# An early-fusion transformer block on one core: value rows projected once and spread by transfers, and the softmax scaling moved one unit later

## The chip, the cores and the metric

The kernel runs on one core of a Trainium2 chip. The time is device microseconds of one execution. The kernel before was timed three times (1350.53, 1351.06 and 1357.54 us; median 1351.06 us), and one more execution was taken with the hardware profiler on. TensorE is PE in the profile, VectorE is DVE, ScalarE is ACT, GpSimd is POOL, and SyncE, which here only issues transfers, is SP.

## The reference

For 32 images, patches are turned into 196 tokens of width 128, 77 text tokens are appended (273 tokens in all), and one attention layer and one mixture-of-experts layer follow. Cut to what matters here:

```
h = concat([patches(x) @ w_tok.T + b, txt], axis=1)          # 32 x 273 x 128
a = layernorm(h)
q, k, v = heads((a @ w_qkv.T + b_qkv))                       # 8 heads of 16
q, k = rope2d(q), rope2d(k)
logits = mix_heads(q @ k.T * scale, w_pre)                   # heads mixed before the softmax
attn   = mix_heads(softmax(logits), w_post)                  # and once more behind it
h = h + (attn @ v) @ w_out.T + b_out
y = layernorm(h)                                             # the block's norm
y = layernorm(y) * ln_g + ln_b                               # the expert layer's own norm
p = softmax(y @ Wg); best two experts e of 8, with shares c
o = sum over the two: c * (gelu(y @ W1[e] + b1[e]) @ W2[e] + b2[e])
out = h + layernorm(x + o) * out_g + out_b                   # x: the expert layer's input
```

Both head mixings are folded into matrix products. The first scales the query rows by w_pre for each output head (the tile qs). The second scales the value rows by w_post (the tile VP), so that one accumulation over all heads gives the attention output.

## The kernel before

Everything is written by hand: each engine has its own program, and semaphores join them. An engine runs its instructions strictly in the order in which they are written, and so does each queue of transfers.

The work has three stages. In the first, the images go through attention, norm, gate and routing, and each token's row is scattered to a list in memory for each of its two experts. In the second, 76 tiles of 256 rows go through the experts. In the third, each image is put together and written out. The change touches the first stage, and of the others only a load.

The first stage is a software pipeline of steps. In step i, an engine works on several images at once: the scores of image i, the first norm and the projections of image i+1, the token products of image i+2, the second norm and the gate of image i-2, and the routing of image i-3. A step has 9 units, u = 0 to 8. A unit takes two blocks of 128 score rows (4 heads by 32 tokens) against all 273 tokens:

- PE: `scores` writes two score blocks to PS, for which there are two places that alternate; it waits until the exponentials of the unit before last have read theirs. `weighted` does two products of the attention output (turned by VP, summed in a bank of their own over a whole image).
- DVE: `row_max` (nmax from PS), `row_sums` (rsum, the reciprocal of the sums), `turn` (a transpose of E in blocks of 32 into `turned`).
- ACT: `exps` (E from PS and nmax, with the sums), `scaled` (E by rsum, in place), and `q_scale`, 8 of them in a step, for the query rows of qs.

The rest of a step's work is put between these by `if u == ...` in each engine's `step`. For the values, `normedT` copies the transposed tokens xnT into SBUF four times over (1,152 columns), and `vproj` multiplies them in three parts of three blocks, so that each of the 4 heads of a group gets its own copy of the projected rows in PSUM. `values` then weights each part by w_post into VP for both head groups. The second norm is done in two scales: `normed2` makes y, `xhat` makes xr from y, and POOL's `norm2` and `kept2` work out the scales with three small chains that have one power each. SP issues, in each step, the write of H1, two swaps of rope halves (`swapped`), the text load and the image load, each behind a wait.

E has three buffers (EB = 3). `scaled` and `row_sums` stand one unit behind the exponentials, and `turn` two:

```
# DVE                                     # ACT
row_sums(u - 1)   # waits for exps(u-1)   scaled(u - 1)   # waits for row_sums(u-1)
row_max(u)                                q_scale(...)
turn(u - 2)                               exps(u)         # waits for row_max(u)
... the step's other work                 ... the step's other work
```

Of the kernel before, what the change touches and what calls it, by code (L numbers as in the profile page):

```python
# [25 lines left out]
B, C, IMG, P16 = 32, 3, 224, 16  # L26
HP = IMG // P16
TXT, D, NH, DH = 77, 128, 8, 16
NE, FH = 8, 512
# [14 lines left out]
EB = 3  # L44
# [39 lines left out]
def early_fusion_kernel(nc, x, txt, w_tok, w_qkv, small_in, w1, b2, w2, rope, tail, tiota,  # L84
# [5 lines left out]
    with ctx:  # L90
# [26 lines left out]
        b2c = sb("b2c", [128, NE * D])  # L117
# [21 lines left out]
        xnT = sb("xnT", [D, NB, HR, KB])  # L139
# [12 lines left out]
        E = sb("E", [128, EB, 2, NPAD])  # L152
        bvs = sb("bvs", [D, 2])
# [4 lines left out]
        nr2 = sb("nr2", [R, 2, NT])  # L158
        kept = sb("kept", [R, B, 2, NT])
        nm2 = sb("nm2", [R, NT])  # L160
        tv2 = sb("tv2", [R, 3, NT])
        rr2 = sb("rr2", [R, NT])
        y2 = sb("y2", [R, NT, D])
# [48 lines left out]
        def parts(buf, count, size, at=0):  # L212
# [20 lines left out]
        names = """tok_weights qkv_weights small_weights w1_loaded w2_loaded setup_gpsimd w1_hi bv_sum bv_cols bv_ps bout_sb  # L233
            weights_rounded b1_ps b1_kept x0 x1 txt_loaded kept_h swap_q swap_k
            tok_ps xnT_ps q_ps k_ps v_ps h0 bn1 bn2 bn3 stats1 stats2 stats3 rstd1 rstd1_steps xn xnT_sb hb sin_q sin_k
            rope_q rope_k q_sb k_sb q_scaled vp scores_ps max exp recip probs probsT av_ps attn_sb proj_ps h1
            rstd2 kept_norm rstd2_steps y2 xhat x2T_ps x2T_sb gate_ps gate_sb top8 logit_gap gap_exp choice_steps masks both
# [80 lines left out]
        def _(sp):  # L318
# [41 lines left out]


            sp.wait_ge(S["w2_loaded"], 64)
# [49 lines left out]
        def _(pool):  # L412
            g_ = nc.gpsimd
            g_.memset(H0[:], 0.0).then_inc(S["setup_gpsimd"], 1)
            g_.memset(E[:], 0.0).then_inc(S["setup_gpsimd"], 1)
            g_.memset(oT[:], 0.0).then_inc(S["setup_gpsimd"], 1)
            g_.memset(mhalf[:], -0.5)
# [45 lines left out]
            def norm2(b):  # L463
# [6 lines left out]
                g_.tensor_tensor(tv2[:, 0], mv2[:, :, 1], epsT[:], ALU.add).then_inc(st, 1)  # L470
                pool.wait_ge(st, 6 * b + 1)
                g_.tensor_tensor(nr2[:, 0], tv2[:, 0], mhalf[:], ALU.pow).then_inc(st, 1)
                pool.wait_ge(st, 6 * b + 2)
                g_.tensor_tensor(nm2[:], mv2[:, :, 0], nr2[:, 0], ALU.mult)
                g_.tensor_tensor(tv2[:, 1], mv2[:, :, 1], nr2[:, 0], ALU.mult).then_inc(st, 1)
                pool.wait_ge(st, 6 * b + 3)
                g_.tensor_tensor(nr2[:, 1], nm2[:], mone[:], ALU.mult).then_inc(S["rstd2"], 1)

            def kept2(b):

                st = S["rstd2_steps"]
# [903 lines left out]
```

## Time and profile before

| | |
|---|---|
| time, median of 3 runs | 1351.06 us |
| time of the profiled execution | 1348.94 us |
| its span, first to last instruction | 1347.0 us |
| busy: PE, DVE, ACT, POOL | 1165.0, 985.2, 999.3, 782.7 us |
| exponentials of the first stage, first to last start | 31.7 to 910.4 us |

The first stage takes some 930 us of the span, in 32 steps. The rows below are from a stretch of 300 us in its middle. "Busy" is the time in which an engine runs an instruction; "idle before" is the time it stood still just ahead of one, with the instruction that ended the wait. Matrix products are pipelined, and a float32 product counts as two instructions.

### The profile page before, as it was taken

How to read it: one execution, taken by the hardware profiler on the slowest of the kernel's cores; microseconds unless marked ns; L12 is line 12 of the kernel's file. 1: busy time of each engine (PE TensorE's matmuls, PEld its weight loads, DVE VectorE, ACT ScalarE, POOL GpSimd, SP SyncE). 2: the span in 40 equal slices, each digit the busy share in tenths (PEclk: the TensorE clock that was granted, in tenths of full speed). 3: DMA queues.
4: the chain of work that ended last, by engine and by line, in shares of the span. 5: the costliest groups of instructions: out<-in, count | busy, mean ns of one | idle time of the engine just before them, and what ended most of it. 6: DMA issues, size and time to landing. Idle time of an engine off the chain costs nothing.

```text
span 1347.0 us, 29403 instructions
## 1 busy us (share of the span) xinstructions
PE 1165.0 (86%) x7082; PEld 984.4 (73%) x7083; DVE 985.2 (73%) x3131; ACT 999.3 (74%) x2880; POOL 782.7 (58%) x1585
## 2 busy tenths in 40 slices
PE   5888999899989999899989999984499999997774
PEld 4777777777777777777777777763499999995321
DVE  3778788888888888878888888863466666664665
ACT  1588888888888888888888888883255555553776
POOL 2113655665566665665566565667466666665766
PEclk8899999999999999999999999987699999998998
DMA  7111211112111211112111211100322222222663
GB/s 274 29 35 40 60 52 50 47 49 63 46 51 47 64 45 47 47 48 62 46 51 47 64 47 32 30 22 28 87 82 76 81 77 80 81 82 78 185 183 108
DMA packets 79436, 91.72 MB, mean 68 GB/s; under 512 B 13252, under 2 KB 69695, under 8 KB 78994
## 3 DMA queue, kind: packets, MB, share of 16 engines
q1 hardware_dynamic: 67504, 66.48, 17.4%
q0 software_dynamic: 11008, 19.06, 4.6%
q10 hardware_dynamic: 866, 5.55, 1.1%
q8 instruction: 20, 0.33, 0.1%
q14 instruction: 38, 0.31, 0.1%
HBM read 51.94 MB, written 30.64 MB: 61 GB/s over the span
## 4 chain that ended last, share of the span: by engine, by line
PE 49%; DVE 24%; issue 11%; ACT 8%; POOL 6%; DMA 2%; DVEq 1%; SPq 0%; ACTq 0%; POOLq 0%
PE PS L1133 10%; PE PS L1281 10%; PE PS L1150 7%; DVE turned L844 6%; PE PS L1082 6%; DVE bst L774 3%; PE PS L1268 3%; PE PS L1269 3%; PE PS L1270 3%; DVE nmax L832 2%; DVE VP L820 2%; ACT E L635 2%; PE PS L1115 2%; ACT qs L625 2%; PE PS L1256 1%
## 5 line engine op out<-in xcount | busy, mean ns | idle before, releaser
L1133 PE MATMUL PS<-kT,qs 128*128 128x273 f32 x1152 | 324.0, 404 | 58.7 <-ACT qs L625 54.2
L644 ACT ACTIVATE E<-E,rsum 128x273 f32<-128x273 f32 x576 | 269.0, 515 | 106.8 <-DVE rsum L827 106.6
L1150 PE MATMUL PS<-turned,VP 128*128 128x273 f32 x1152 | 315.8, 397 | 8.4 <-ACT oT L653 3.0
L1133 PEld LDWEIGHTS PS<-kT,qs 128*128 128x128 f32 x1152 | 206.5, 192 | 98.1 <-issue 49.3
L635 ACT ACTIVATE E<-PS,nmax 128x273 f32<-128x273 f32 x576 | 270.0, 473 | 5.0 <-DVE nmax L832 4.6
L1150 PEld LDWEIGHTS PS<-turned,VP 128*128 128x128 f32 x1152 | 217.1, 191 | 65.3 <-DVE VP L820 11.2
L832 DVE TENSOR_REDUCE nmax<-PS 128x2 f32<-128x546 f32 x288 | 206.2, 716 | 25.7 <-PE PS L1133 23.4
L544 POOL DMA_INDIRECT dram_routed<-xr,slu x192 | 190.8, 994 | 55.4 <-issue 55.4
L844 DVE STREAM_TRANSPOSE turned<-E 128x576 f32<-128x576 f32 x288 | 221.4, 769 | 0.0
L585 POOL DMA_INDIRECT dram_results<-arena,du x152 | 156.7, 1031 | 63.3 <-issue 62.3
L1281 PE MATMUL PS<-w2s,VP 128*128 x1216 | 147.7, 275 | 0.0
L734 ACT ACTIVATE VP<-PS,b1f 128x256 f32<-128x256 f32 x304 | 119.2, 474 | 33.8 <-PE PS L1270 33.8
L1281 PEld LDWEIGHTS PS<-w2s,VP 128*128 128x128 f32 x1216 | 142.2, 192 | 0.0
L625 ACT ACTIVATE qs<-qT,small 128x288 f32<-128x288 f32 x256 | 132.9, 521 | 8.7 <-POOL qT L454 8.7
L820 DVE TENSOR_TENSOR VP<-PS,small 128x768 f32<-128x768 f32 x96 | 91.3, 951 | 28.9 <-PE PS L1115 28.9
L635 ACT ACTIVATION_READ_ACCUMULATOR E<-PS,nmax 128x1 f32 x576 | 111.1, 193 | 0.0
L827 DVE RECIPROCAL rsum<-esum 128x2 f32<-128x2 f32 x288 | 44.5, 155 | 89.9 <-ACT E L635 89.7
L1082 PEld LDWEIGHTS PS<-wtok,arena 128*98 128x98 f32 x768 | 97.9, 171 | 12.0 <-issue 1.3
L725 ACT CAST rounded<-PS 128x256 fp32r<-128x256 f32 x76 | 28.3, 372 | 104.4 <-PE PS L1256 104.4
L1082 PE MATMUL PS<-wtok,arena 128*98 128x128 f32 x768 | 102.8, 280 | 0.3 <-DVE rc L812 0.2
L1268 PE MATMUL PS<-rounded 128*128 128x256 f32 x304 | 92.9, 305 | 0.2 <-issue 0.2
L495 POOL TENSOR_TENSOR ed<-ed,one 98x3 f32<-98x3 f32 x32 | 6.2, 193 | 143.8 <-ACT ed L690 143.8
(156 smaller groups left out, 2159.6 us busy)
## 6 DMA issues: line engine op xcount, KB each, us to landing
arena<-in_x SPq DMA_DIRECT2D x32, 588.0 KB, 3.8
arena<-dram_routed SPq DMA_DIRECT2D x76, 144.0 KB, 2.4
swapped<-rsn SPq DMA_DIRECT2D x128, 72.0 KB, 2.0
turned<-dram_results SPq DMA_DIRECT2D x32, 196.0 KB
dram_h<-H SPq DMA_DIRECT2D x32, 147.0 KB
w1hl<-dram_h SPq DMA_DIRECT2D x32, 147.0 KB
out<-VP SPq DMA_DIRECT2D x32, 98.0 KB
dram_routed<-xr,slu POOLq DMA_INDIRECT x192, 2.4
```

The source lines that it names most:

```text
L544: g_.indirect_dma_start(out=routed, out_offset=bass.IndirectOffsetOnAxis(ap=slu[0:rows, par, k, t:t + 1], axis=0), in_=xr[0:rows, par, t, ...
L585: g_.indirect_dma_start(out=results.rearrange("n (k d) -> (n k) d", k=2), out_offset=bass.IndirectOffsetOnAxis(ap=du[:, u, h, :], axis=0), ...
L625: nc.scalar.activation(qs[:, g // HR, :, g % HR, :], qT[:].rearrange("p (b n) -> p b n", b=NB), ACT.Copy, scale=wpre[:, g:g + 1]).then_inc ...
L635: nc.scalar.activation(E[:, u % EB, t, 0:N], PS[:, 2 * ((par + u) % 2) + t, 0:N], ACT.Exp, bias=nmax[:, u, t:t + 1], accum_out=esum[:, u, ...
L644: last = nc.scalar.activation(rows, rows, ACT.Copy, scale=rsum[:, u, t:t + 1])
L832: v.tensor_reduce(nmax[:, u], PS[:, b0:b0 + 2, 0:N], AX.X, ALU.max, negate=True).then_inc(S["max"], 1)
L844: v.transpose(to, E[:, u % EB]).then_inc(S["probsT"], 1)
L1082: last = mm(PS[0:R, MA, t * D:(t + 1) * D], xt[:, p, q, t * R:(t + 1) * R], wtok[:, q, :], start=(q == 0), stop=(q == QP - 1))
L1133: last = mm(PS[:, 2 * ((par + u) % 2) + t, 0:N], qs[:, g, block].rearrange("p a n -> p (a n)"), kT[:, par, 0:N], start=True, stop=True)
L1150: last = mm(PS[:, ACC, 0:N], VP[:, par, m // NB, m % NB, :], TA[:, par, m // NB, m % NB, 0:N], start=(m == 0), stop=(m == 2 * NB - 1))
L1268: mm(o, whi[:, cols], xhi[:, u % 2], start=True, stop=False)
L1281: last = mm(o, GT[:, u % 2, c, h * 128:(h + 1) * 128], w2s[:, bass.ds(e * FH + c * D, D)], start=(c == 0), stop=(c == FC - 1))
```

## The change

The values are projected once for each token: xnT holds its 288 columns once, `vproj` is one part of three products of 96 rows, and ACT's new `kept_values` copies the 96 x 384 result from PSUM to `vsb`. SP's new `spread_values` issues 12 transfers from `vsb` to `spread`, which copy the rows to the four heads' partitions. DVE (`values_low`, head group 0, in two pieces) and POOL (`values_high`, head group 1, in three) then weight them into VP from SBUF.

The second norm becomes one scale: POOL's `norm2` works out both powers in one instruction over six columns, ACT's `normed2` is gone, and `xhat` reads H1 itself.

`scaled` now stands two units behind the exponentials, `turn` three, and E has six buffers. On DVE, `row_max` and `turn` come ahead of `row_sums`. Much of the other work is moved to other units: `normedT` ahead of `exps`, the token products to units 3 to 5, `proj` to unit 8, `top` from unit 0 of the next step to unit 7, `gap_exp` to unit 8, and POOL's scatters to units 5 to 8. The expert bias b2 shares its place with `spread` and is loaded by SP behind the first stage.

```diff
-EB = 3
+EB = 6
+VT = NB // 3
...
-        b2c = sb("b2c", [128, NE * D])
+        spread = sb("spread", [128, NB * D])
+        vrep = spread[:].rearrange("p (b d) -> p b d", b=NB)
+        b2c = spread[:, 0:NE * D]
...
-        xnT = sb("xnT", [D, NB, HR, KB])
+        xnT = sb("xnT", [D, NPAD])
...
+            def spread_values(j):
+
+                sp.wait_ge(S["v_sb"], j + 1)
+                sp.wait_ge(S["vp_low"], j + 1)
+                sp.wait_ge(S["vp_high"], j + 1)
+                for n in range(VT):
+                    for a in range(HR):
+                        sp.dma_start(vrep[a * KB:(a + 1) * KB].rearrange("p (r n) d -> p r n d", n=VT)[:, :, n],
+                                     vsb[n * KB:(n + 1) * KB]).then_inc(S["swap_v"], 16)
+
             def step(i, par):
+                if here(i):
+                    spread_values(i)
...
+                g_.tensor_tensor(nm2[:], mv2[:, :, 0], mone[:], ALU.mult)
+                g_.tensor_tensor(tv2[:, 0], mv2[:, :, 1], epsT[:], ALU.add)
+                g_.tensor_scalar(tv2[:, 1], mv2[:, :, 1], 1.0 + EPS, EPS * EPS, ALU.mult, ALU.add).then_inc(st, 1)
+                pool.wait_ge(st, 2 * b + 1)
+                g_.tensor_tensor(nr2[:, 0:2], tv2[:], mhalf[:].unsqueeze(1).broadcast_to([R, 2, NT]), ALU.pow
+                                 ).then_inc(st, 1)
+                pool.wait_ge(st, 2 * b + 2)
+                g_.tensor_tensor(nr2[:, 2:4], nr2[:, 0:2], nm2[:].unsqueeze(1).broadcast_to([R, 2, NT]), ALU.mult
+                                 ).then_inc(S["rstd2"], 1)
...
+            def values_high(b, par, r):
+
+                pool.wait_ge(S["swap_v"], 16 * VT * HR * (b + 1))
+                if not below(b, 2):
+                    pool.wait_ge(S["av_ps"], NU * (b - 1))
+                done = g_.tensor_tensor(VP[:, par, 1, 3 * r:3 * r + 3], vrep[:, 3 * r:3 * r + 3],
+                                        wpost[:, 1].unsqueeze(1).broadcast_to([128, 3, D]), ALU.mult)
...
-                nc.scalar.copy(xnT[:], PS[:, MA, 0:NPAD].rearrange("p (b n) -> p b n", b=NB).unsqueeze(2).broadcast_to(
-                    [D, NB, HR, KB])).then_inc(S["xnT_sb"], 1)
+                    act.wait_ge(S["v_ps"], b)
+                nc.scalar.copy(xnT[:], PS[:, MA, 0:NPAD]).then_inc(S["xnT_sb"], 1)
+
+            def kept_values(b):
+                act.wait_ge(S["v_ps"], b + 1)
+                if not below(b, 1):
+                    act.wait_ge(S["swap_v"], 16 * VT * HR * b)
+                nc.scalar.copy(vsb[:], PS[0:VT * KB, MC, 0:3 * D].rearrange("p (r d) -> p r d", r=3)
+                               ).then_inc(S["v_sb"], 1)
...
-                    last = nc.scalar.activation(xr[:, par, t, 0:D], y2[:, t, :], ACT.Copy, scale=rr2[:, t:t + 1])
+                    last = nc.scalar.activation(xr[:, par, t, 0:D], H1[:, t, :], ACT.Identity, bias=nr2[:, 3, t:t + 1],
+                                                scale=nr2[:, 1, t:t + 1])
...
-                    j, before = done_before(i, u, 1)
+                    j, before = done_before(i, u, 2)
                     if here(j):
-                        scaled(j, before)
...
-                v.tensor_tensor(VP[:, par, :, 3 * r:3 * r + 3],
-                                PS[:, MC, 0:3 * D].rearrange("p (b d) -> p b d", b=3).unsqueeze(1).broadcast_to(
-                                    [128, NG, 3, D]),
-                                wpost.unsqueeze(2).broadcast_to([128, NG, 3, D]), ALU.mult).then_inc(S["vp"], 1)
+                    dve.wait_ge(S["av_ps"], NU * (b - 1))
+                done = v.tensor_tensor(VP[:, par, 0, first:last], vrep[:, first:last],
+                                       wpost[:, 0].unsqueeze(1).broadcast_to([128, last - first, D]), ALU.mult)
...
-                for n in range(3):
-                    last = mm(PS[:, MC, n * D:(n + 1) * D], xnT[:, 3 * r + n].rearrange("p a n -> p (a n)"),
+                for r in range(3):
+                    last = mm(PS[0:VT * KB, MC, r * D:(r + 1) * D], xnT[:, r * VT * KB:(r + 1) * VT * KB],
                               wqkv[:, 2 * D:3 * D], start=True, stop=True)
...
                 if n == 0:
                     pe.wait_ge(S["probsT"], NU * i + NU // 2 + 1)
-                    pe.wait_ge(S["vp"], 3 * i + 3)
+                    pe.wait_ge(S["vp_low"], i + 2)
```

Three places show what moves. The first is ACT's program from `exps` of unit 2 to `exps` of unit 4. E is the exponentials' tile; the row that reads PS is `exps`, the one that reads E is `scaled`. Before:

```order
L635 ACTIVATE E,esum<-PS,nmax 128x273 x2
L675 ACTIVATE y<-H,nr 98x128 x3
L644 ACTIVATE E<-E,rsum 128x273 x2
L635 ACTIVATE E,esum<-PS,nmax 128x273 x2
L685 ACTIVATE xr<-y,rr 98x128 x3
```

And of the change, from `scaled` ahead of unit 2's `exps` on:

```order
L665 ACTIVATE E<-E,rsum 128x273 x2
L646 ACTIVATE qs<-qT,small 128x9x32 x2
L656 ACTIVATE E,esum<-PS,nmax 128x273 x2
L665 ACTIVATE E<-E,rsum 128x273 x2
L702 ACTIVATE xr<-H,nr 98x128 x3
L656 ACTIVATE E,esum<-PS,nmax 128x273 x2
```

The y rows are gone, the xr rows stand ahead of unit 3's `exps` rather than behind unit 4's, and each `scaled` (L665) now works on the exponentials of two units earlier rather than of the unit just ahead of it.

The second place is DVE's program in units 8 and 0, with the semaphores that each row waits for. Before, from `row_sums` on:

```order
L827 RECIPROCAL rsum<-esum 128x2 [waits exp]
L832 TENSOR_REDUCE nmax<-PS 128x2 [waits scores_ps]
L844 STREAM_TRANSPOSE turned<-E 128x2x9x32 [waits av_ps,probs]
L799 TENSOR_SCALAR xn<-H,mv,rs 98x128 [waits xnT_ps,rstd1]
L799 TENSOR_SCALAR xn<-H,mv,rs 98x128 x2
L820 TENSOR_TENSOR VP<-PS,small 128x2x384 [waits av_ps,v_ps]
L859 COPY gl<-PS 98x24 [waits gate_ps]
L827 RECIPROCAL rsum<-esum 128x2 [waits exp]
```

And of the change, the same units:

```order
L854 TENSOR_REDUCE nmax<-PS 128x2 [waits scores_ps]
L866 STREAM_TRANSPOSE turned<-E 128x2x9x32 [waits av_ps,probs]
L849 RECIPROCAL rsum<-esum 128x2 [waits exp]
L821 TENSOR_SCALAR xn<-H,mv,rs 98x128 [waits xnT_ps,rstd1]
L821 TENSOR_SCALAR xn<-H,mv,rs 98x128 x2
L901 CAST ixf<-ix 98x3x2 [waits choice_steps]
L903 TENSOR_TENSOR eq<-small,ixf 98x48 [waits choice_steps]
L910 TENSOR_TENSOR mk<-eq,small 98x48 [waits slots,choice_steps]
L854 TENSOR_REDUCE nmax<-PS 128x2 [waits scores_ps]
```

The reciprocal, which stood behind all the other work of the unit before and ahead of the maximum, now stands behind its own unit's maximum and transpose and ahead of the other work. The weighting of the values (VP) has left this place.

The third place is SP's program, one step. Before, all of it:

```order
L350 DMA dram_h<-H 98x384
L344 DMA swapped<-rsn 64x288 x2
L332 DMA H<-in_txt 77x128
L344 DMA swapped<-rsn 64x288 x2
L324 DMA arena<-in_x 128x1176
```

And of the change, up to the second swap:

```order
L355 DMA spread<-vsb 32x3x128 x12
L364 DMA dram_h<-H 98x384
L346 DMA swapped<-rsn 64x288 x2
L334 DMA H<-in_txt 77x128
L346 DMA swapped<-rsn 64x288 x2
```

Twelve transfers stand at the head of each step, and the five others keep their order behind them.

## Rows read from the trace of the kernel before

**Rows 1.** Busy time by stretch (us, with instruction counts), granted clock, DMA share, GB/s.

```profile
200.00:500.00 300.00, 273.99 (x1550) 229.38 (x1549) 250.46 (x766) 263.05 (x787) 182.38 (x405) 1.00 0.18 52
500.00:800.00 300.00, 273.95 (x1556) 229.48 (x1556) 250.67 (x763) 263.88 (x788) 184.04 (x407) 1.00 0.18 51
...
940.00:960.00 20.00, 0.66 (x6) 0.57 (x6) 9.12 (x35) 1.22 (x2) 14.61 (x27) 0.50 0.34 96
```

**Rows 2.** Groups of instructions, 500 to 800 us: busy, mean ns | idle before.

```profile
L644 ACT ACTIVATE E<-E,rsum 128x273 f32<-128x273 f32 x198 | 92.4, 515 | 33.1 <-DVE rsum L827 32.9
...
L675 ACT ACTIVATE y<-H,nr 98x128 f32<-98x128 f32 x33 | 13.9, 484 | 0.7
L659 ACT COPY xnT<-PS 128x1152 f32<-128x1152 f32 x11 | 12.2, 1105 | 0.0
...
L685 ACT ACTIVATE xr<-y,rr 98x128 f32<-98x128 f32 x33 | 10.8, 391 | 2.1 <-POOL rr L486 1.4
...
L653 ACT COPY oT<-PS 128x273 f32<-128x273 f32 x11 | 4.2, 378 | 0.0
```

**Rows 3.** Who waited for whom, 500 to 800 us: total us, times, longest.

```profile
POOL ed L495 <- ACT ed L690: 50.6, 11, 4.6
ACT E L644 <- DVE rsum L827: 32.9, 55, 0.8
POOL rs L435 <- DVE mv L779: 32.1, 11, 3.1
DVE rsum L827 <- ACT E L635: 28.6, 33, 1.5
...
PE PS L1133 <- ACT qs L625: 19.0, 22, 1.5
```

**Rows 4.** The chain of waits, 618 to 650 us: start, length, what.

```profile
626.95 0.92 PE PS L1133 x4
627.88 0.92 PE PS L1150 x4
...
632.39 0.67 PE PS L1115 x6
...
640.29 0.07 DVE rsum L827
...
644.61 1.02 ACT E L635 x4
```

**Rows 5.** Instructions in order of time at 640 us, ACT's wait in brackets.

```profile
640.21 0.15 DVE L827 RECIPROCAL rsum<-esum 128x2 f32<-128x2 f32 x1
...
640.40 0.94 ACT L644 ACTIVATE E<-E,rsum 128x273 f32<-128x273 f32 x2 [0.82 <-DVE rsum L827]
```

**Rows 6.** Groups of DVE and POOL, 500 to 800 us.

```profile
L544 POOL DMA_INDIRECT dram_routed<-xr,slu x66 | 65.4, 991 | 20.1 <-issue 20.1
...
L820 DVE TENSOR_TENSOR VP<-PS,small 128x768 f32<-128x768 f32 x33 | 31.4, 952 | 9.2 <-PE PS L1115 9.2
...
L446 POOL TENSOR_TENSOR HB<-H,small 98x384 f32<-98x384 f32 x11 | 11.0, 1002 | 0.6
...
L486 POOL TENSOR_TENSOR rr<-tv,mhalf 98x3 f32<-98x3 f32 x11 | 9.5, 860 | 0.9
...
L888 DVE TENSOR_TENSOR mk<-eq,small 98x48 f32<-98x48 f32 x11 | 2.3, 210 | 0.4
...
L482 POOL TENSOR_TENSOR tv<-tv,nr 98x3 f32<-98x3 f32 x11 | 2.2, 196 | 0.0
```

**Rows 7.** SP's swap line: issue ns min/median/max, then us to landing.

```profile
L344 SPq DMA_DIRECT2D swapped<-rsn x128: 461/561/713, 20.1 to 873.8; - x128
...
DMA to landing us min/median/max: 1.9/2.0/5.2
```

**Rows 8.** DVE's normed rows over the run: ns min/median/max, first and last start.

```profile
L799 DVE TENSOR_SCALAR xn<-H,mv,rs x96: 310/341/1022, 15.3 to 858.3; 98x128 f32<-98x128 f32 x96
```

**Rows 9.** Instructions in order of time at 28.6 us, both engines.

```profile
28.60 1.00 POOL L446 TENSOR_TENSOR HB<-H,small 98x384 f32<-98x384 f32 x1
28.66 1.53 DVE L799 TENSOR_SCALAR xn<-H,mv,rs 98x128 f32<-98x128 f32 x3 [1.49 <-POOL rs L437]
```

**Rows 10.** The exponentials' line over the whole run: ns, first and last start.

```profile
L635 ACT ACTIVATE E<-PS,nmax x576: 465/472/499, 31.7 to 910.4; 128x273 f32<-128x273 f32 x192
```

More of the change, by code:

```diff
@@ L534, in place, with scatter @@
                 g_.tensor_copy(slu[:, par], sl[:, :, :, 0]).then_inc(S["slots"], 1)
-            def scatter(j, par, k):
-                if k == 0:
+            def scatter(j, par, first, count):
+                if first == 0:
                     pool.wait_ge(S["slots"], j + 1)
@@ L541, in scatter @@
                     carry_wait(par)
-                for t in range(NT):
+                for k, t in [divmod(n, NT) for n in range(first, first + count)]:
                     rows = R if t < 2 else TXT
@@ L668, in x2_T, with xhat @@
                                      ).then_inc(S["x2T_sb"], 1)
-            def normed2(j):
+            def xhat(j, par):
                 act.wait_ge(S["rstd2"], j + 1)
-                if not below(j, 1):
-                    act.wait_ge(S["xhat"], j)
-                for t in range(NT):
-                    last = nc.scalar.activation(y2[:, t, :], H1[:, t, :], ACT.Identity, bias=nr2[:, 1, t:t + 1],
-                                                scale=nr2[:, 0, t:t + 1])
-                last.then_inc(S["y2"], 1)
-            def xhat(j, par):
-                act.wait_ge(S["y2"], j + 1)
-                act.wait_ge(S["rstd2_steps"], 6 * j + 6)
                 if not below(j, 2):
@@ L693, in step @@
                 for u in range(NU):
[L694 removed]
+                    if u == 1 and here(i + 1):
+                        normedT(i + 1)
+                    if u == 8 and here(i - 1):
                         attn_out(i - 1)
[L696 removed]
+                    j, before = done_before(i, u, 2)
                     if here(j):
[L698 to L699 removed]
+                        scaled(j, par if u >= 2 else 1 - par, before)
+                    if u < 3 and here(i):
                         q_scale(i, HR + u)
[L701 to L702 removed]
+                    if u == 2 and here(i):
+                        q_scale(i, HR + 3)
+                    if u == 3 and here(i - 2):
+                        xhat(i - 2, par)
+                    if u in (5, 6) and here(i + 1):
+                        q_scale(i + 1, u - 5)
+                    if u in (6, 7) and here(i + 1):
+                        q_scale(i + 1, u - 4)
+                    if u == 5 and here(i - 2):
+                        x2_T(i - 2)
+                    if u == 8 and here(i + 1):
+                        kept_values(i + 1)
+                    if u == 8 and here(i - 2):
+                        gap_exp(i - 2)
                     if here(i):
                         exps(i, par, u)
[L705 to L714 removed]
             steps(step)(act)
@@ L916, in step @@
                 for u in range(NU):
+                    if here(i):
+                        row_max(i, par, u)
+                    j, before = done_before(i, u, 3)
+                    if here(j):
+                        turn(j, par if u >= 3 else 1 - par, before)
                     j, before = done_before(i, u, 1)
@@ L931, in step @@
                         rope_mul(i + 1, 0)
-                    if u == 2 and here(i):
-                        values(i, par, 2)
+                    if u == 3 and here(i + 1):
+                        rope_mul(i + 1, 1)
                     if u == 3 and here(i - 3):
```

177 lines of the change are left out of this document (71 added, 106 removed).

## The prediction

> **What bounds the kernel now.** I read the busy time by stretch first. It shows a flat middle: the two stretches of 300 us from 200 us on agree within 1% for every engine, the granted clock is 1.00, and no engine is full [rows 1]. 11 images pass in 300 us (the xnT copy runs 11 times [rows 2]), so a step takes 27.3 us. In a step PE is busy 273.95 / 11 = 24.9 us, ACT 24.0, DVE 22.8 and POOL 16.7.
>
> Then I read ACT's groups and the list of waits. ACT is busy for 263.9 us of the 300 and stands idle for 33.1 us ahead of one line, `scaled`, waiting for the reciprocal [rows 2, 3]. Together that is 297 us: ACT either works or waits for DVE's reciprocal. The wait is 3.0 us in a step. So the pace is that of ACT with this wait in it, and PE follows: its largest wait on ACT is for the last scaled query rows, 19.0 us in 300 [rows 3].
>
> The chain of waits and the order of time say why the reciprocal is late. It takes 0.15 us itself, but DVE runs in order, and at 640.21 it came behind the norm and the weighting of values; `scaled` had then waited 0.82 us [rows 4, 5]. In turn DVE waited for the exponentials in front of the reciprocal (28.6 us in 300 [rows 3]), with the next maximum queued behind it. Two engines pass one token to and fro, and any other work on either lengthens the round.
>
> **The change, part by part**, for one step.
>
> *Scaling one unit later.* `scaled(u-2)` needs a reciprocal that DVE makes in unit u-1, behind that unit's maximum and transpose and ahead of its other work; ACT meanwhile runs `exps(u-1)`, 1.02 us for the pair [rows 4]. I take the 3.0 us wait as gone. It could come back in part if DVE falls behind by more than such a pair. What is late next is `exps`, which still waits for the maximum; behind it on ACT stands everything else. A maximum needs only scores, and scores need only the exponentials of two units earlier, so one unit of slack remains. Six E buffers cover the longer life of a block: `exps(u)` waits for `turn(u-6)`, which was three units ago.
>
> *Work taken off ACT.* The xnT copy shrinks from 1,152 columns (1.105 us) to 288; the nearest row is the oT copy of 273 columns, 0.378 us [rows 2]: -0.73. The three y rows go: 13.9 / 11 = -1.26. The three xr rows become of the y rows' form: 1.26 in place of 10.8 / 11 = 0.98: +0.28. The new copy of 384 columns lies on the line between 0.378 us for 273 and 1.105 us for 1,152: +0.47. ACT then works 24.0 - 1.24 = 22.8 us in a step.
>
> *Work taken off PE.* The 18 instructions of `vproj` become 6. Six take 0.67 us in the chain [rows 4], so 12 fewer are -1.34. PE then works 24.9 - 1.3 = 23.6 us. Where PE pauses, busy time also counts the tail of the last product, which the next would have covered; with fewer pauses some of it goes. In the chain a unit's scores and `weighted` follow each other at 0.92 us each [rows 4], 16.6 us of a step. For the range I put the floor at 23.0, and take 23.6.
>
> *DVE.* Three weightings of 768 columns go (3 x 0.952 = 2.86). In their place come one of 384 and one of 768 columns from SBUF. No row has this form at this size; 48 columns from SBUF took 0.210 us and 768 from PSUM 0.952 us [rows 6], so 384 take about 0.56: together 1.5. DVE: 22.8 - 1.4 = 21.4 us.
>
> *POOL.* Three weightings of 384 columns come; the nearest row is 1.002 us [rows 6]: +3.0. The norm loses one of two powers (0.86) and a few steps of 0.2 us. Its remaining power has six columns where the row has three: between 0.86 (nothing more) and 1.53 (0.86 plus the 0.67 by which a power exceeds a multiply of 0.196). So the norm saves 0.5 to 1.3. The gaps ahead of the scatters are 20.1 / 11 = 1.8 us that POOL can't use [rows 6]. POOL is taken up for 16.7 + 1.8 + 3.0 - (0.5 to 1.3) = 20.2 to 21.0 us: now close to the others, but below PE. Its long waits of today, for `gap_exp` and for the statistics (50.6 and 32.1 us in 300 [rows 3]), are the slack this is paid from.
>
> *SP.* Twelve transfers of 48 KB. A swap of 72 KB took 0.56 us to issue (0.46 to 0.71) and 2.0 us to land [rows 7]. The twelve issue in 5.5 to 8.5 us and have landed by 7.5 to 10.5 us behind `kept_values`, which ACT runs in unit 8. DVE asks for them in unit 4: four units of 24.0 / 9 = 2.7 us and a unit's exponentials later, 11.7 us. I cost them at nothing; units 0 to 3 are the cover, 1.2 us at the slow end. Behind them on SP stand the H1 write, the swaps and the image load. The first swap is asked for in unit 2, some 7 us in, and is needed by ACT's `q_scale` in unit 5: hidden.
>
> *New waits on PE.* `weighted` of unit 8 now waits for `attn_out` of the same unit, which on ACT follows unit 7's `exps`; behind it stand `proj` and the next step's scores. `queries` wait for `normedT`, which follows unit 0's `exps`. Each costs between nothing and what PE is ahead of ACT, at most a pair of exponentials and the copy (1.02 + 0.38 [rows 2, 4]). I take 0.4 in all, since PE is then the fullest engine and not far ahead.
>
> *The rest.* The other moves change order, not work. The first image's start and the last images' way through the routing stay: there POOL is busy (14.61 of 20 us at 940 [rows 1]), with work that the change shortens by under 1 us an image. Stages two and three are untouched; b2 is loaded under that routing.
>
> **Sum.** PE's 23.6 and 0.4 of waits give 24.0 us for a step, 3.3 less than 27.3. The exponentials start from 31.7 to 910.4 us [rows 10]: 32 steps, of which the first is filled by weight preparation, so I count 31. 31 x 3.3 = 102 us, and 1348.94 - 102 = 1247 us. The profiled execution's 1348.94 us is 2 us under the median of the runs, 0.2%, so I make no correction. With a step of 23.0 it would be 1348.9 - 133 = 1216; at 24.6, which leaves 1.0 us of waits, 1265.
>
> **The rivals.**
>
> *A shared port.* At 28.66 us DVE's norm rows, which take 0.34 us each, took 1.53 for three, with one of 1.02, while POOL's 1.00 us addition ran from 28.60 [rows 8, 9]. So a POOL operation can hold up a DVE operation. The new weightings on the two engines stand in neighbouring units. Two on DVE held for 1.0 us each make DVE 23.4; three on POOL held for 0.96 each make it 23.9; with the waits they pass on, a step of 24.6 to 25.7 and 1265 to 1299 us. Against it: over the run those rows have a median of 341 ns [rows 8], so it is not the rule today. The Trainium skill, "SBUF — State Buffer", section "SBUF: two separate sides", has the pair shared by GpSimd and VectorE as an exclusive lock held for a whole instruction, taken also by a VectorE operation with two SBUF inputs, which the new weightings are and the old, with one input in PSUM, were not. By that rule the hold-up is to be expected wherever the two meet.
>
> *The spread too slow* (the slower side). Its place is DVE's unit 4. The twelve have 11.7 - 2.0 = 9.7 us to issue, 0.81 us each; beyond that DVE waits, and with it the maximum, ACT and PE. The gain is gone at 0.81 + 3.3 / 12 = 1.08 us each. If they ran one behind another at 2.0 us, 24 us and the three units of weighting until SP may begin again make a step of about 32: 1348.9 + 31 x 4.7 = 1495 us. For it: only pairs of transfers were seen so close together. Against it: the second of a pair lands in the same 2.0 us [rows 7]. The Trainium skill, "DMA: Bandwidth & Descriptors", section "Bandwidth", calls transfers under 64 KB descriptor-dominated, and these have 48.
>
> *No change.* The wait on the reciprocal turns into one on the maximum. As ACT's own work falls to 22.8 us, that wait would have to grow from 3.0 to 4.5 us for a step of 27.3 again: 1345 to 1355 us. Against it: on DVE no wait for the exponentials of the unit just ahead stands in front of the maximum any more.
>
> **How the numbers follow.** The forecast (1216 to 1265, most likely 1247) 0.64; the port 0.24; under 1216 by better filling 0.02; no change 0.04; the spread too slow 0.06, of which most ends above the old time. The range takes the forecast and the port without its last few us: 1220 to 1292. A measurement of this kernel tells 0.5% (7 us) from no change; faster 0.90, same 0.04, slower 0.06.
>
> **What would show it.** Right: a step of about 24 us; ACT's wait ahead of `scaled` near zero; PE over 95% busy between 200 and 800 us; xnT at about 0.38 us; the 12 transfers issued in 7 us. Wrong: DVE idle ahead of VP (spread too slow); VP rows on DVE or POOL of uneven length up to 2 us (port); ACT idle ahead of `exps` for 3 us in a step (no change); POOL without idle time (then its weightings or its power cost more than I take).

## The result and the profile after

| | before | after |
|---|---|---|
| median of the runs, us | 1350.80 (4 runs) | 1223.58 (4 runs, 1222.33 to 1224.57) |
| profiled execution: time, span | 1348.94, 1347.0 | 1224.57, 1222.6 |
| ratio, 95% interval | | 0.9054 [0.9015, 0.9092] |

The change takes 127 us, 9.5%. In a later comparison (last experiment) the same kernel had a median of 1229.78 us and a ratio of 0.9097 [0.9062, 0.9133].

The two stretches of [rows 1], now after the change: busy PE, weight loads, DVE, ACT, POOL, then granted clock, DMA share and GB/s.

```profile
200.00:500.00 300.00, 294.50 (x1645) 245.08 (x1644) 273.79 (x866) 281.56 (x886) 252.50 (x474) 1.00 0.32 84
500.00:800.00 300.00, 289.84 (x1583) 238.82 (x1583) 268.63 (x852) 275.87 (x868) 254.62 (x474) 1.00 0.29 75
```

PE is 98% busy in the first stretch, against 91%; in the second the last steps run out. POOL has risen from 16.7 to 252.50 / 12.63 = 20.0 us a step (12.63 steps pass in 300 us, below): the three weightings that it took over.

The oT copy runs once in each step, so its first and last start in a stretch give the step. First before, from 200 to 700 us (ns min/median/max, first and last start):

```profile
L653 ACT COPY oT<-PS x18: 377/378/379, 222.1 to 688.7; 128x273 f32<-128x273 f32 x18
```

And after, there and over the whole run:

```profile
L674 ACT COPY oT<-PS x21: 383/385/386, 220.3 to 695.2; 128x273 f32<-128x273 f32 x21
L674 ACT COPY oT<-PS x32: 383/385/416, 79.5 to 802.4; 128x273 f32<-128x273 f32 x32
```

In the middle a step took (688.7 - 222.1) / 17 = 27.45 us and takes (695.2 - 220.3) / 20 = 23.75 us. Over the run the oT copy doesn't compare, since `attn_out` stands one unit later on ACT after the change (unit 8, before it unit 7). The exponentials keep their place. Here is their line over the run, to be held against [rows 10], and their first row of the second step, before (L635) and after (L656):

```profile
L656 ACT ACTIVATE E<-PS,nmax x576: 469/491/532, 29.7 to 787.7; 128x273 f32<-128x273 f32 x192
```

```profile
66.81 0.47 ACT L635 ACTIVATE E<-PS,nmax 128x273 f32<-128x273 f32 x1
...
60.01 0.49 ACT L656 ACTIVATE E<-PS,nmax 128x273 f32<-128x273 f32 x1 [1.08 <-DVE nmax L854]
```

The spans differ by 124.4 us. Of these, 66.8 - 60.0 = 6.8 us were won by the start of the second step, (910.4 - 66.8) - (787.7 - 60.0) = 115.9 in the 31 steps from there to the last exponentials (but for a last unit), and (1347.0 - 910.4) - (1222.6 - 787.7) = 1.7 behind them.

The list of waits from 300 to 600 us, 12 or 13 steps, answers to [rows 3]:

```profile
POOL dram_routed L564 <- issue: 18.7, 74, 0.3
ACT E L656 <- DVE nmax L854: 17.9, 37, 0.8
DVE nmax L854 <- PE PS L1151: 17.9, 29, 1.1
...
PE PS L1169 <- ACT oT L674: 2.9, 12, 0.2
...
PE PS L1121 <- ACT xnT L680: 2.0, 6, 0.4
```

ACT's wait for the reciprocal, 32.9 us before, is no longer there; POOL's for `gap_exp` and the statistics (50.6 and 32.1 us) have left the head of the list as well. ACT now waits for the maximum, 17.9 us, and DVE's maximum waits for PE's scores, 17.9 us as well: both stand behind PE. PE itself waits little, and for the two copies that the prediction named: 2.9 + 2.0 us in 12.6 steps, 0.4 us a step.

The groups of the same stretch, with the lines that the change added or made smaller (busy us, mean ns | idle before); they answer to [rows 2, 6]:

```profile
L506 POOL TENSOR_TENSOR VP<-spread,small 128x384 f32<-128x384 f32 x38 | 38.1, 1004 | 0.5
L491 POOL TENSOR_TENSOR nr<-tv,mhalf 98x6 f32<-98x6 f32 x13 | 17.6, 1353 | 1.1
L702 ACT ACTIVATE xr<-H,nr 98x128 f32<-98x128 f32 x39 | 16.5, 500 | 0.0
L447 POOL TENSOR_TENSOR holdp<-epsT 98x1 f32<-98x1 f32 x26 | 15.2, 584 | 2.6 <-POOL sl L548 2.6
L842 DVE TENSOR_TENSOR VP<-spread,small 128x768 f32<-128x768 f32 x13 | 13.8, 1065 | 0.0
L892 DVE TENSOR_TENSOR dl<-m 98x3 f32<-98x3 f32 x12 | 7.9, 658 | 0.4
L842 DVE TENSOR_TENSOR VP<-spread,small 128x384 f32<-128x384 f32 x13 | 7.2, 555 | 0.0
L686 ACT COPY vsb<-PS 96x384 f32<-96x384 f32 x12 | 5.6, 467 | 0.0
L680 ACT COPY xnT<-PS 128x288 f32<-128x288 f32 x12 | 4.8, 396 | 0.0
```

The line of the spread over the run, then the twelve transfers of one step in the order of time, with rows of DVE and POOL ahead of them:

```profile
L355 SPq DMA_DIRECT2D spread<-vsb x384: 591/599/1467, 27.4 to 773.6; - x192
```

```profile
404.75 1.16 DVE L842 TENSOR_TENSOR VP<-spread,small 128x768 f32<-128x768 f32 x1
...
405.04 0.92 POOL L447 TENSOR_TENSOR holdp<-epsT 98x1 f32<-98x1 f32 x1
...
410.66 0.99 POOL L506 TENSOR_TENSOR VP<-spread,small 128x384 f32<-128x384 f32 x1
...
410.92 0.76 DVE L892 TENSOR_TENSOR dl<-m 98x3 f32<-98x3 f32 x1
...
411.75 0.47 ACT L686 COPY vsb<-PS 96x384 f32<-96x384 f32 x1
...
412.25 7.74 SPq L355 DMA_DIRECT2D spread<-vsb  x12
```

The transfers begin when vsb's copy ends at 412.22, take 0.60 us each to issue, and the last is out at 420.0. DVE has no idle time ahead of either VP group, so nobody waits for them. In the same rows a three-column subtraction on DVE (dl) starts 0.26 us after a POOL weighting and ends 0.03 us after it, and a one-column operation on POOL (holdp) starts 0.29 us after a DVE weighting and ends 0.05 us after it: both are held up.

### The profile page after: what moved, and what is told of

Read it like the earlier page. It is cut to its first block, busy times and chain, and to the rows that moved or that the text cites. A ratio compares the mean times of both kernels' runs of the same rounds, so it can differ in the third digit from the quotient of the medians.

```text
span 1222.6 us, 28860 instructions
## 1 busy us (share of the span) xinstructions
PE 1106.3 (90%) x6698; PEld 930.8 (76%) x6699; DVE 943.2 (77%) x3099; ACT 942.3 (77%) x2816; POOL 885.4 (72%) x1585
## 4 chain that ended last, share of the span: by engine, by line
PE 62%; DVE 15%; POOL 8%; issue 7%; ACT 5%; DMA 2%; DVEq 1%; SPq 0%; POOLq 0%; ACTq 0%
PE PS L1151 14%; PE PS L1169 13%; PE PS L1296 11%; PE PS L1103 7%; DVE turned L866 3%; PE PS L1283 3%; PE PS L1285 3%; PE PS L1284 3%; DVE nmax L854 3%; DVE bst L796 3%; POOL dram_routed L564 2%; ACT E L656 2%; PE PS L1121 2%; ACT w2s L769 2%; PE PS L1271 1%
## 5 line engine op out<-in xcount | busy, mean ns | idle before, releaser
L1151 PE MATMUL PS<-kT,qs 128*128 128x273 f32 x1152 | 320.4, 401 | 7.7 <-ACT E L656 5.8
L656 ACT ACTIVATE E<-PS,nmax 128x273 f32<-128x273 f32 x576 | 277.2, 493 | 54.9 <-DVE nmax L854 53.7
L665 ACT ACTIVATE E<-E,rsum 128x273 f32<-128x273 f32 x576 | 272.9, 534 | 0.1
L564 POOL DMA_INDIRECT dram_routed<-xr,slu x192 | 194.5, 1013 | 49.4 <-issue 49.4
L1151 PEld LDWEIGHTS PS<-kT,qs 128*128 128x128 f32 x1152 | 200.1, 191 | 37.0 <-ACT E L656 7.1
L656 ACT ACTIVATION_READ_ACCUMULATOR E<-PS,nmax 128x1 f32 x576 | 120.2, 209 | 0.0
L506 POOL TENSOR_TENSOR VP<-spread,small 128x384 f32<-128x384 f32 x96 | 98.0, 1023 | 1.1
L1283 PE MATMUL PS<-rounded 128*128 128x256 f32 x304 | 92.8, 305 | 0.0
L1049 DVE TENSOR_TENSOR arena<-PS,spread 128x256 f32<-128x256 f32 x76 | 32.3, 425 | 70.4 <-PE PS L1296 70.4
L1285 PE MATMUL PS<-rounded 128*128 128x256 f32 x304 | 86.0, 283 | 0.0
```

The lines of the kernel that those rows point to most:

```text
L564: g_.indirect_dma_start(out=routed, out_offset=bass.IndirectOffsetOnAxis(ap=slu[0:rows, par, k, t:t + 1], axis=0), in_=xr[0:rows, par, t, ...
L656: nc.scalar.activation(E[:, (par * NU + u) % EB, t, 0:N], PS[:, 2 * ((par + u) % 2) + t, 0:N], ACT.Exp, bias=nmax[:, u, t:t + 1], accum_ou ...
L665: last = nc.scalar.activation(rows, rows, ACT.Copy, scale=rsum[:, u, t:t + 1])
L1151: last = mm(PS[:, 2 * ((par + u) % 2) + t, 0:N], qs[:, g, block].rearrange("p a n -> p (a n)"), kT[:, par, 0:N], start=True, stop=True)
L1283: mm(o, whi[:, cols], xhi[:, u % 2], start=True, stop=False)
```

## The experiments

The theory: two limits went. ACT's wait for the reciprocal went with the lag, and the products, rows and copies went that PE and ACT would otherwise have stood at; PE's products, with its waits, now set the pace. Its rivals: the lag alone is the gain; ACT, or the round from ACT over DVE to PE, still sets the pace; the shared port or the spread holds the new step up.

### The lag alone

The kernel before, with `scaled`, `turn` and `weighted` one unit later, six E buffers and DVE's new order; b2 moves into a free part of VP to make room. Values and second norm stay as before.

```diff
-EB = 3
+EB = 6
...
-                    j, before = done_before(i, u, 1)
+                    j, before = done_before(i, u, 2)
                     if here(j):
-                        scaled(j, before)
+                        scaled(j, par if u >= 2 else 1 - par, before)
...
-                    if u >= 7 and here(i):
-                        weighted(i, par, u - 7)
-                    if u < 7 and here(i - 1):
-                        weighted(i - 1, 1 - par, u + 2)
+                    if u == 8 and here(i):
+                        weighted(i, par, 0)
+                    if u < 8 and here(i - 1):
+                        weighted(i - 1, 1 - par, u + 1)
```

> The kernel before with one part of the change alone: six E buffers, scaled two units behind the exponentials, turn three, row_max and turn ahead of row_sums on DVE, and the attention products one unit later (b2 loaded behind the first stage, into a free part of VP, to make room). Theory 1, the pace came from ACT waiting for the reciprocal: that wait, 3.0 us in a step, goes; PE keeps its 18 value products, so the step falls to between 24.3 us (23.2 us as now, and 12 products of 0.11 us more) and 25.5 (some of the old wait for query rows left), and the time to 1264 to 1300 us. Theory 2, the gain came from the work taken off the engines: within 1% of the kernel before, 1338 to 1351 us, with the wait back at another place.

Measured: 1313.14 us (1307.36 to 1314.45), ratio 0.9688 [0.9639, 0.9736], a step of 26.27 us. That lies between the ranges expected. Its waits from 300 to 600 us:

```profile
DVE nmax L834 <- PE PS L1136: 25.2, 32, 1.3
ACT E L637 <- DVE nmax L834: 24.1, 41, 0.9
...
PE PS L1136 <- ACT qs L627: 8.6, 11, 0.8
PE PS L1153 <- ACT oT L655: 6.5, 11, 0.7
```

The wait for the reciprocal is gone here too. Of its 3.0 us a step only 1.2 came out in the time: DVE and ACT now wait for PE, and PE for ACT's query rows and oT copies, 15.1 us in 11.4 steps, 1.3 us a step. PE still had the 18 products and ACT the longer copy and the y rows.

### The change without the lag

```diff
-                    j, before = done_before(i, u, 2)
+                    j, before = done_before(i, u, 1)
                     if here(j):
-                        scaled(j, par if u >= 2 else 1 - par, before)
+                        scaled(j, par if u >= 1 else 1 - par, before)
...
-                    if here(i):
-                        row_max(i, par, u)
-                    j, before = done_before(i, u, 3)
-                    if here(j):
-                        turn(j, par if u >= 3 else 1 - par, before)
                     j, before = done_before(i, u, 1)
                     if here(j):
                         row_sums(j, before)
+                    if here(i):
+                        row_max(i, par, u)
+                    j, before = done_before(i, u, 2)
+                    if here(j):
+                        turn(j, par if u >= 2 else 1 - par, before)
```

> The changed kernel with scaled back at one unit and turn at two, and row_sums again ahead of row_max on DVE; values, norm and all other places as in the change. Theory 1: ACT waits for the reciprocal again, 2 to 3 us in a step; 21.8 us of work and that wait make 24 to 25 us, 1250 to 1285 us. Theory 2: the work is still gone, so within 1% of the changed kernel, up to 1236 us.

Measured: 1297.13 us (1286.95 to 1297.75), ratio 0.9559 [0.9501, 0.9617], a step of 25.66 us; above what was expected. The waits from 300 to 600 us:

```profile
DVE rsum L849 <- ACT E L656: 33.4, 49, 1.0
ACT E L665 <- DVE rsum L849: 28.9, 83, 0.8
...
PE PS L1169 <- ACT oT L674: 18.8, 11, 1.7
```

The old token is back: DVE waits for the exponentials, ACT for the reciprocal, 28.9 us in 11.7 steps, 2.5 us a step.

In this profile the granted clock also fell inside the stretch, as here:

```profile
220.00:240.00 20.00, 19.51 (x101) 16.54 (x102) 15.96 (x48) 16.80 (x52) 14.54 (x31) 0.91 0.28 66
```

By their oT copies, the four steps of the 18 that meet such a fall took 26.62 us and the 14 others 25.38 on average. Three of the run's four times, 1296.76 to 1297.75 us, have a mean clock of 0.945 to 0.952; the fourth, 1286.95 us, has 0.962.

So each half alone brings a part: the lag 1.18 us (27.45 to 26.27), the other half 1.79 (to 25.66) or 2.07 (to 25.38, away from the falls). Both together bring 3.70, more than the sum of 2.97 to 3.25. Each half ends at the limit that the other removes. The second half holds the taken-off work and also the moves of work to other units; no run parts the two.

### Spare rows on ACT

Adds work and changes nothing in the result: ACT works out three more rows of the second norm's form in unit 4 and nobody reads them.

```diff
+            def spare(j):
+                act.wait_ge(S["rstd2"], j + 1)
+                for t in range(NT):
+                    nc.scalar.activation(y2[:, t, :], H1[:, t, :], ACT.Identity, bias=nr2[:, 2, t:t + 1],
+                                         scale=nr2[:, 0, t:t + 1])
...
+                    if u == 4 and here(i - 2):
+                        spare(i - 2)
```

> The changed kernel with three more ACT rows in unit 4 of each step, of the form of the y rows that the change took away (they write to a tile that nothing reads): 1.3 to 1.5 us more work for ACT in a step. Theory 1, PE sets the pace now: ACT has 1.4 us of idle time in a step to pay this from, so 0 to 0.4 us a step, 1224 to 1236 us. Theory 2, ACT's work sets it: 1.3 to 1.5 us a step, 1264 to 1270 us.

Measured: 1229.45 us (1228.55 to 1242.18), ratio 0.9115 [0.9051, 0.9178], as the theory expected; a step of 23.78 us against 23.75. The busy time from 300 to 600 us (order as above):

```profile
300.00:600.00 300.00, 293.51 (x1647) 245.91 (x1647) 269.68 (x867) 293.40 (x924) 251.95 (x469) 1.00 0.33 84
```

ACT's busy time rose from 282.06 to 293.40 us, 0.9 us a step, and the step stayed. ACT had 17.94 us of idle time there, 1.4 us a step, and the rows went into it: its 22.3 us of work a step are not what makes the step 23.75. The rows don't fill that idle time, so what still more work on ACT would cost is not shown.

### The value products twice, and three times

The six products of `vproj` are made twice, then three times, into the same place with the same result.

```diff
-                for r in range(3):
+                for r in (0, 1, 2, 0, 1, 2):
```

> The changed kernel with the three value products made twice over (the second time with the same result): 6 more PE instructions, 0.67 us in a step. Theory 1, PE sets the pace: 0.67 us in each of 31 steps, 1224 + 21 = 1245 us. Theory 2, another engine or the passing to and fro sets it: no change, 1224 us.

> The changed kernel with the value products made three times over, 12 more PE instructions in a step. Twice over, PE was busy for 299.96 us of 300 and the step grew by only 0.08 us, so the first 0.59 of 0.67 us went into pauses. Theory 1: there are none left, and the next 0.67 us costs all of it: a step of 24.5 us (23.83 + 0.67), some 23 us above the changed kernel. Theory 2, PE is not the pace: a step of 23.8 to 23.9 us again.

Measured, twice: 1234.88 us (1227.86 to 1239.37), ratio 0.9108 [0.9051, 0.9165], a step of 23.83 us, well under what was expected: 0.08 us for the six. Three times: 1248.65 us (1240.22 to 1255.71), ratio 0.9265 [0.9217, 0.9313], a step of 24.25 us: 0.42 more. The busy time from 300 to 600 us with the products twice:

```profile
300.00:600.00 300.00, 299.96 (x1721) 255.39 (x1720) 273.20 (x883) 281.91 (x886) 254.57 (x470) 1.00 0.33 84
```

and three times, with one step's 18 products in the order of time below:

```profile
300.00:600.00 300.00, 300.00 (x1755) 257.86 (x1755) 265.08 (x853) 276.71 (x867) 245.29 (x463) 1.00 0.32 83
```

```profile
415.65 2.13 PE L1133 MATMUL PS<-wqkv,xnT 128*96 128x128 f32 x18
417.62 1.09 PE L1151 MATMUL PS<-kT,qs 128*128 128x273 f32 x4
```

From the start of the 18 to the start of what follows are 1.97 us, so six take 0.66 us. The first six extra go into pauses that PE had; with them it is busy for 299.96 of 300 us. Of the next six, 0.42 of 0.66 us show in the step. With the products three times PE never stands still, so its work without a pause is 24.25 - 2 x 0.66 = 22.9 us a step for the changed kernel, whose step of 23.75 holds some 0.8 us of pauses, 0.4 of them visible as idle time. No other engine's row comes near 300. The visible pauses of the changed kernel lie at two places in PE's order of time:

```profile
409.85 1.08 PE L1151 MATMUL PS<-kT,qs 128*128 128x273 f32 x4
411.18 1.16 PE L1169 MATMUL PS<-turned,VP 128*128 128x273 f32 x4 [0.25 <-ACT oT L674]
...
415.87 1.08 PE L1169 MATMUL PS<-turned,VP 128*128 128x273 f32 x4
417.27 0.75 PE L1121 MATMUL PS<-xnT,wqkv 128*128 128x288 f32 x2 [0.31 <-ACT xnT L680]
```

Elsewhere the next product starts 0.92 us after the start of such a row of four instructions (412.83 to 413.75). Here it starts 1.33 us after it, where it needs oT, and 1.40 us where it needs xnT. The first wait comes in each step and the second in every other one (12 and 6 in the list above), and from 400 us on the steps take 23.4 and 24.0 us in turn. So the step is PE's work and, for the most part, its waits for ACT's two copies. No run takes work off PE in the changed kernel, so a shorter step from that is not shown.

### The two copies ahead of the exponentials

The two new waits of PE, for oT and xnT, are taken away by their order on ACT.

```diff
-                    if u == 1 and here(i + 1):
-                        normedT(i + 1)
-                    if u == 8 and here(i - 1):
-                        attn_out(i - 1)
...
+                    if u == 0 and here(i + 1):
+                        normedT(i + 1)
+                    if u == 7 and here(i - 1):
+                        attn_out(i - 1)
                     if here(i):
                         exps(i, par, u)
```

> The changed kernel with two ACT copies one place earlier: attn_out ahead of unit 7's exps (it stood behind it, at the head of unit 8), and normedT ahead of unit 0's exps (it stood behind it). PE waits for each once in a step (0.25 and 0.31 us seen at 411 and 417 us, and the pause behind the last product on top). Theory 1, PE sets the pace with 0.4 to 0.6 us of pauses in a step of 23.75 us: the step falls to 23.2 to 23.4 us and the time by 11 to 17 us, to 1207 to 1213 us. Rival, ACT's exponentials are late already and each copy ahead of them only moves the wait to the maxima: no change, 1224 us.

Measured: 1221.76 us (1220.43 to 1230.50, 6 runs), ratio 0.9058 [0.9023, 0.9092], a step of 23.66 us. The first theory's gain didn't come. From 300 to 600 us the two waits are gone, and in their place stand:

```profile
PEld PS L1113 <- DVE xn L821: 9.3, 13, 0.9
...
PE PS L1113 <- DVE xn L821: 3.6, 12, 0.4
```

PE now waits for DVE's normed rows. The next kernel takes up that wait.

### And the normed rows ahead of the experts' indices

The kernel above, with the index search of `top` moved behind the normed rows of unit 8.

```diff
-                for t in range(NT):
-                    last = v.max_index(ix8[:, t, :], m8[:, t, :], gl[:, t, :])
-                last.then_inc(S["choice_steps"], 1)
-
             def experts(j):
 
                 cs = S["choice_steps"]
+                for t in range(NT):
+                    last = v.max_index(ix8[:, t, :], m8[:, t, :], gl[:, t, :])
+                last.then_inc(cs, 1)
```

> Edit: the two copies stand as in e5_two_copies_earlier, and DVE looks up the experts' indices (0.5 us) behind the normed rows of unit 8 rather than ahead of that unit's maximum. Theory (PE sets the pace, and its waits are all that is left to win): in e5 PE stood still ahead of the turns of xn for 3.6 us in 300, and its weight loads for 9.3 us, because DVE's rows came late. With them 0.5 us earlier that wait goes, the step falls from 23.66 us by 0.25 to 0.4, and the time from 1221 to 1209 to 1214 us. Rival (the engines pass work round in a ring, so that a wait taken away comes back at the next place): the wait on xn goes, PE waits for the exponentials or for turned blocks in its stead, the step stays at 23.6 to 23.7 us and the time at 1218 to 1224 us.

Measured: 1231.64 us (1220.57 to 1235.57, 6 runs), ratio 0.9113 [0.9079, 0.9148]; in the profiled execution (1220.57 us) a step of 23.67 us. The rival holds: the wait for xn shrank to 2.0 us on the weight loads, and from 300 to 600 us PE waits elsewhere:

```profile
PEld PS L1151 <- ACT E L656: 7.8, 12, 0.9
...
PE PS L1151 <- ACT E L656: 2.9, 6, 0.5
```

PE is 297.10 us busy there against 295.06 in the changed kernel. What is taken away at one place comes back at the next, for 0.1 us of step. Neither version beats the changed kernel by more than its runs differ.

### All weighting on DVE

POOL's three weightings are given to DVE, which takes two of 384 and two of 768 columns; so DVE's rows meet no weighting on POOL.

```diff
-                    if u in (5, 6, 7) and here(i):
-                        values_high(i, par, u - 5)
...
+                for g in range(NG):
+                    done = v.tensor_tensor(VP[:, par, g, first:last], vrep[:, first:last],
+                                           wpost[:, g].unsqueeze(1).broadcast_to([128, last - first, D]), ALU.mult)
```

> The changed kernel with POOL's three weightings given to DVE, which then makes both head groups itself; POOL has 3 us less in a step, DVE 1.5 us more. If a POOL operation with two inputs from SBUF holds up one of DVE and the other way round: DVE's dl row falls from a median of 0.54 us to 0.17 as in the kernel before, the weightings of 384 and 768 columns from 0.57 to 1.16 us to an even 0.53 and 0.95, and POOL's holdp behind them to 0.19. If not, the rows stay uneven. As PE sets the pace the time changes by less than 1% either way in theory 1 (1215 to 1236 us).

Measured: 1235.43 us (1231.05 to 1242.59), ratio 0.9156 [0.9111, 0.92], a step of 23.85 us. The groups from 300 to 600 us:

```profile
L841 DVE TENSOR_TENSOR VP<-spread,small 128x768 f32<-128x768 f32 x24 | 21.6, 944 | 0.0
L841 DVE TENSOR_TENSOR VP<-spread,small 128x384 f32<-128x384 f32 x24 | 12.2, 546 | 0.0
...
L447 POOL TENSOR_TENSOR holdp<-epsT 98x1 f32<-98x1 f32 x24 | 5.8, 241 | 2.0 <-POOL sl L548 2.0
...
L891 DVE TENSOR_TENSOR dl<-m 98x3 f32<-98x3 f32 x13 | 2.1, 163 | 0.4
```

DVE's dl falls from 658 ns to 163, its 768 columns from 1065 to 944, POOL's holdp from 584 to 241, as expected if the two engines hold each other up in the changed kernel, in both directions. What that alone costs this run doesn't show, since DVE also has 0.6 us more work a step (280.57 / 12.58 against 273.79 / 12.63 from 200 to 500 us). The bound on it comes from the tripled products: all pauses of PE, whatever they come from, are 0.8 us a step.

### The change again

The changed kernel beside the last version of the copies, on one chip.

> The changed kernel as it is, beside e8 on the same chip. Both theories: 1221 to 1226 us, a step of 23.75 us; it is the measure for e8, and its spread over the runs shows what the clock's start costs the changed kernel.

Measured: 1229.78 us (six runs: 1224.12, 1224.13, 1224.27, 1235.30, 1236.12, 1236.19). Three runs at 1224, as expected, and three at 1236, which was not. The profiled execution (1236.12 us, span 1234.2) is one of the long ones; its start, then its oT copies over the run:

```profile
30.00:40.00 10.00, 10.00 (x40) 9.00 (x39) 2.43 (x6) 5.33 (x17) 0.00 (x0) 0.50 0.26 53
40.00:50.00 10.00, 10.00 (x36) 8.82 (x37) 5.84 (x7) 1.87 (x6) 2.81 (x3) 0.50 0.11 27
```

```profile
L674 ACT COPY oT<-PS x32: 382/385/422, 91.6 to 811.6; 128x273 f32<-128x273 f32 x32
```

The same start in the first profile of the changed kernel:

```profile
30.00:40.00 10.00, 10.00 (x74) 9.31 (x73) 5.47 (x12) 7.86 (x26) 0.80 (x1) 1.00 0.34 71
40.00:50.00 10.00, 7.84 (x53) 6.55 (x51) 9.93 (x12) 4.91 (x15) 4.39 (x3) 1.00 0.25 75
```

Between 30 and 40 us PE is busy throughout in both, with 40 instructions at a granted clock of 0.50 (1.2 GHz) and 74 at 1.00 (2.4 GHz). The first oT copy comes 91.6 - 79.5 = 12.1 us later, which is all of the 11.6 us between the spans; the step is (683.1 - 208.6) / 20 = 23.73 us from 200 to 700 us, as before. The profiles of the kernel without the lag, of the products twice, of the two copies alone and of all weighting on DVE also have 0.50 at 30 to 40 us, so steps compare these kernels better than medians do (without the lag, with the falls of the clock inside the stretch in mind).

## Why the prediction was right, and where its sizes were off

The forecast was 1247 us in a range of 1220 to 1292; the case that it called likeliest came, 23 us shorter.

**The bound.** ACT with its wait for the reciprocal in it was a limit: without the lag the wait is back (2.5 us a step), with the lag alone it is gone. But the change also had to take work away. The lag alone gave 1.18 us of the 3.0, since PE stood next in line. The prediction's sum, which takes PE's work and waits and not ACT's wait as the new step, is the right form.

**The step: 24.0 us forecast, 23.75 measured.** PE's busy time is 294.50 us in 300 / 23.75 = 12.63 steps, 23.3 us and not 23.6; the waits of 0.4 us are as taken. The 0.3 us is what the prediction said might go with the pauses. Counted by PE's work without a pause, the tripled products give 22.9 us, just under the floor of 23.0 that it named, and 0.8 us of pauses. So against that count the forecast had 0.7 us too much work and 0.4 too little waiting, and that these offset each other is luck. The old step was counted as 11 images in 300 us, 27.3; the oT copies give 27.45. The saving in a step was sized at 3.3 us and is 3.70; over the 31 steps 115.9 us were saved in place of 102. This is the larger part of the miss, 13.9 us.

**The two ends: nothing forecast, 8.5 us measured.** By the start of the second step 6.8 us were won. The old kernel's profile has a granted clock of 0.90 and 0.61 from 30 to 50 us where the new one has 1.00, and in the profile of its repeated run, at 0.50, the same new kernel starts its second step at 72.2 us, later than the old one at 66.8. So the 6.8 us can't be put down to the change; as far as these runs show, this part of the gain is chance. Behind the last exponentials 1.7 us were won, where the prediction had the routing stay, but for under 1 us an image; no run looks for their cause. 13.9 us of the steps and 8.5 of the ends are the 22.4 by which 1247 was too long for the profiled run.

**ACT, DVE, POOL.** 22.3, 21.7 and 20.0 us busy a step, with POOL's 1.5 us of gaps ahead of its scatters 21.5 in all, against 22.8, 21.4 and 20.2 to 21.0. The prices: xnT 0.396 (0.378 taken), vsb 0.467 (0.47), the three xr rows 1.50 (1.26), power 1.35 (between 0.86 and 1.53), POOL's weighting 1.004 (1.002), DVE's 0.555 and 1.065 (0.56 and 0.95). xr and DVE's 768 columns are the ones that were wrong by more than a tenth. ACT's longer rows need care: with fewer gaps its recorded lengths grow (`scaled` from 515 to 537 ns, while a pair still takes 0.95 us in the order of time).

**The spread.** 0.60 us each, in the 0.46 to 0.71 taken; 7.74 us for twelve; nobody waits. The Trainium skill, "DMA: Bandwidth & Descriptors", section "Bandwidth", calls transfers under 64 KB descriptor-dominated, beside figures for transfers from HBM to SBUF. These go from SBUF to SBUF, and the trace shows only that the time to issue one didn't follow its bytes: 0.60 us for 48 KB, 0.56 for the swaps' 72 KB [rows 7]. The cost lay behind other work.

**The port.** The rival's mechanism came and its price did not. Its sign came too: over the run, rows of VP took up to 2.48 us on DVE and 1.75 on POOL. From 300 to 600 us dl went from a mean of 0.164 us to 0.658, holdp from 0.194 to 0.584. The Trainium skill, "SBUF — State Buffer", section "SBUF: two separate sides", describes an exclusive lock held for a whole instruction; the dl that starts 0.26 us into a POOL weighting and ends with it agrees. But DVE and POOL are 26 and 47 us short of full in 300, and neither is a long wait of PE's: all its pauses are 0.8 us a step, where the rival had put the step 0.6 to 1.7 us above the forecast. The rival priced the held rows as if each passed its delay on.

**No change, and the token.** ACT does wait for the maximum, 1.4 us a step, and not the 4.5 us that this rival needed; three more rows on ACT went into that wait at no cost.

**The expectations.** Of each half alone neither range held: one time fell between the two, the other above both. The doubled products were charged as if PE had no pauses, and the tripled ones as if a busy time of 299.96 of 300 us left none: 24.25 us came where 24.5 was expected. For the earlier copies, and for the rows of xn after them, the first theory took a wait removed for time won. Of the repeated kernel, half the runs were 10 us above what was expected.

## What to carry to other kernels

When two changes remove two limits of one pipeline, price them together: alone they gave 1.18 and about 2 us of step, together 3.70. To learn whether an engine sets the pace, give it more work, enough to fill its pauses first: six products cost 0.08 us, the next six 0.42. A test that stays inside the pauses, like the three rows on ACT, only shows that they are there. With PE 98% busy, a wait taken from it at one place came back at the next: two reorderings won 0.1 us of 23.75. And before time is put down to the ends of a run, measure both kernels at a row that the change did not move.

## What the runs showed of the hardware

- The granted clock of TensorE at 30 to 50 us differs between runs of one kernel: 0.50 (1.2 GHz) in one profile and 1.00 (2.4 GHz) in another, with PE 15.37 and 15.94 us busy in the first 30 us. It moves the whole time by 12 us. What decides it was not found.
- A VectorE and a GpSimd operation on SBUF lengthen each other both ways: 98x3 on VectorE from 0.164 to 0.658 us, 98x1 on GpSimd from 0.194 to 0.584 us on average. With the weightings taken off GpSimd they are back at 0.163 and 0.241.
- One power over 98x6 on GpSimd takes 1.353 us, where one over 98x3 took 0.860 before: two in one save 0.37 us.
